# Gated cross-attention and quantised feed-forward: rounding of both weight matrices moved, drain and head reordered, unread transposes added

### What is the reference?

```python
x = x + jnp.tanh(g_xattn[0]) * _L0_xattn_ref(_layernorm(x, axis=-1), ctx_1024, itok, Wq, Wkv, Wo)
x = x + jnp.tanh(g_ffn[0]) * _L0_ffn_ref(_layernorm(x, axis=-1), W_in, b_in, W_out, b_out)

def _L0_ffn_ref(x, W_in, b_in, W_out, b_out):
    W_in_sim = quantize_w8_per(W_in, axis=0)
    W_out_sim = quantize_w8_per(W_out, axis=1)
    x_sim = quantize_a16(x)                 # one scale: 32767 / max|x| over the whole tensor
    hidden = gelu(x_sim @ W_in_sim + b_in)
    hidden_sim = quantize_a16(hidden)       # one scale over the whole tensor
    return hidden_sim @ W_out_sim + b_out

def quantize_w8_per(w, axis):
    amax = jnp.clip(jnp.max(jnp.abs(w), axis=axis, keepdims=True), 1e-08, None)
    scale = 127.0 / amax
    w_q = jnp.clip(jnp.round(w * scale), -128.0, 127.0) / scale
```

### What was edited?

- Output weights: the rounding to integers (eight pieces) and the copy to 16-bit floats go from VectorE, after the first expansion group, to ScalarE in steps 10 to 15; their maxima and scales go from steps 13 to 15 to steps 7 to 9.
- Input weights: the transposes, maximum, rounding and transposes back of the first half go ahead of the last pair's output projection; ScalarE rounds that half before it copies the last pair's attention output.
- Drain: pair 14's transposed attention output goes to another PSUM bank; the last transpose of normalised tokens comes after the matmul that spreads the maximum of x; the second-normalisation statistics of pairs 1, 11 and 13 go to VectorE and those of pairs 4 and 5 to ScalarE.
- Unread transposes of the identity stand at TensorE's waits at the start, in the drain, and before the contraction.
- Head and steps: the order of several pieces of work is changed on TensorE, VectorE and ScalarE; one pair's first-normalisation statistics move from VectorE to ScalarE.

```diff
-        LN2_ACT = (1, 10, 11, 12, 13)
+        LN2_ACT = (4, 5, 10, 12)
...
+            def round_wout(m):
+                act.wait_ge(s_woutsc, 1)
+                for f in range(2 * m, 2 * m + 2):
+                    ins = act.activation(wout_i16[:, f, :], wout_ld[:, f, :], ACT.Copy, scale=sc_wout[:, f:f + 1])
+                ins.then_inc(s_woutr, 1)
+            def keep_wout8(m):
+                act.wait_ge(s_woutr, 2 * m + 2)
+                copy(wout8[:, 4 * m:4 * m + 4, :], wout_i16[:, 4 * m:4 * m + 4, :]).then_inc(s_wout8, 1)
...
+                if ROUND_AT.get(i, 6) < 4:
+                    round_wout(ROUND_AT[i])
+                elif i in ROUND_AT:
+                    keep_wout8(ROUND_AT[i] - 4)
...
+            ROUND_AT = {10: 0, 11: 1, 12: 2, 13: 3, 14: 4, 15: 5}
...
             exp(NP - 1, 1)
-            sums2(NP - 3, 1)
-            squares2(NP - 3, 1)
-            evac_oT(NP - 2, 0, ps_k[:, 0:512])
+            evac_oT(NP - 2, 0, ps_w)
             var_eps(NP - 3, 1)
+            evac_xn2T(NP - 5, 1)
             norm2(NP - 4, 0)
+            round_win(0)
             evac_oT(NP - 1, 1, ps_q)
             var_eps(NP - 2, 0)
             norm2(NP - 3, 1)
-            evac_xn2T(NP - 5, 1)
+            evac_xn2T(NP - 4, 0)
             norm2(NP - 2, 0)
             var_eps(NP - 1, 1)
-            evac_xn2T(NP - 4, 0)
             evac_xn2T(NP - 3, 1)
             norm2(NP - 1, 1)
+            keep_win8(0)
             evac_xn2T(NP - 2, 0)
-            round_win(0)
-            keep_win8(0)
             evac_xn2T(NP - 1, 1)
...
             queries(0, 0)
-            pe.wait_ge(s_kvscale, 1)
-            weight_T(ps_v[:, 512:1024], wo_ld, s_wo, 16, s_woTp)
...
             gather_v(0, 0)
+            gather_k(0, 1)
             queries(1, 1)
-            gather_k(0, 1)
...
-            transpose_xn2(NP - 5, 1, (s_oT, NP - 2))
             pe.wait_ge(s_q, NP)
             spread(ps_q[:, 0:P], s_wrow, s_wall)
-            transpose_o(NP - 2, 0, (s_prod, 2 * NP), ps_k[:, 0:512])
+            pe.wait_ge(s_win, 16)
+            pe.wait_ge(s_prod, 2 * NP)
+            win_T(0)
+            transpose_xn2(NP - 5, 1, (s_oT, NP - 2))
+            transpose_o(NP - 2, 0, (s_p, NP), ps_w)
             attn_out(NP - 2, 0)
             pe.wait_ge(s_rel, 1)
             transpose_o(NP - 1, 1, (s_q, NP), ps_q)
-            pe.wait_ge(s_win, 16)
-            pe.wait_ge(s_oT, NP - 1)
-            win_T(0)
-            attn_out(NP - 1, 1)
-            transpose_xn2(NP - 4, 0, (s_xn2T, NP - 4))
             pe.wait_ge(s_lastpv, 1)
             win_T(1)
+            transpose_xn2(NP - 4, 0, (s_xn2T, NP - 4))
+            attn_out(NP - 1, 1)
+            pe.wait_ge(s_oT, NP - 1)
+            win_back(0)
             transpose_xn2(NP - 3, 1, (s_xn2T, NP - 3))
+            pe.wait_ge(s_x1, NP)
+            idle_work(ps_y, 4)
             transpose_xn2(NP - 2, 0, (s_xn2T, NP - 2))
-            transpose_xn2(NP - 1, 1, (s_xn2T, NP - 1))
             pe.wait_ge(s_oT, NP)
             spread(ps_q[:, 0:P], s_xall, s_qxr)
-            pe.wait_ge(s_p, NP)
-            win_back(0)
-            pe.wait_ge(s_xn2T, NP)
-
+            pe.wait_ge(s_x1, NP)
+            idle_work(ps_y, 4)
+            transpose_xn2(NP - 1, 1, (s_xn2T, NP - 1))
+            pe.wait_ge(s_x1, NP)
+            idle_work(ps_y, 4)
...
+            pe.wait_ge(s_h, NG * FC - FC + 2)
+            idle_work(bank01[:, 0:512], 20)
             pe.wait_ge(s_h, NG * FC)
             spread(bank01[:, 0:P], s_hall, s_qhr)
-            pe.wait_ge(s_wout8, 1)
+            pe.wait_ge(s_wout8, 2)
+            idle_work(bank23[:, 0:512], 16)
...
-            WOUT_AT = (13, 14)
+            WOUT_AT = (7, 8)
...
+            wout_ratio()
             softmax_end(NP - 1, 1)
             residual(NP - 3, 1)
-            wout_ratio()
+            weigh_last(NP - 1, 1)
+            stats2(NP - 3, 1)
             norm_bias(NP - 4, 0)
-            weigh_last(NP - 1, 1)
+            aggregate(NP - 3, 1)
+            win_amax(0)
+            win_levels(0)
             residual(NP - 2, 0)
...
-            for f in range(FC):
-                ins = dve.tensor_scalar(w_i16[:, f, :], wout_ld[:, f, :], sc_wout[:, f:f + 1], None, ALU.mult)
-            link(ins)
-            dve.tensor_copy(wout8[:], w_i16[:]).then_inc(s_wout8, 1)
```

More of the change, by code:

```diff
@@ L137, in flamingo_kernel @@
         ctxT = pre2_r.put("ctxT", [P, C, NB * U], F32)
+        wkv_at = (pre2_r.at + 31) // 32 * 32
         wkvT = pre2_r.put("wkvT", [P, C, 2 * D], F32)
@@ L148, in flamingo_kernel @@
         win_f16 = pre2_r.put("win_f16", [P, FC, D], F16)
+        wout_i16 = Region(wkv_at, 2 * FC * D).put("wout_i16", [P, FC, D], I16)
         seg_t = keep_r.put("seg_t", [P, NT], I32)
@@ L192, in flamingo_kernel @@
         s_wout8, s_rel = sem("wout8_ready"), sem("wout_row_ratio")
+        s_woutsc, s_woutr = sem("wout_scales_ready"), sem("wout_rounded")
         s_tanh = sem("tanh_ready")
@@ L312, in inv_std1 @@
                 if n < 3:
-                    pool.wait_ge(s_mv1, (1, 2, 4)[n])
+                    pool.wait_ge(s_mv1, n + 1)
                     pool.tensor_tensor(ve1[:, at], mv1[:, at, 1], consts[:, 0:at.stop - at.start], ALU.add).then_inc(s_ve1, 1)
                 else:
-                    pool.wait_ge(s_ssq1, 4 * n - 8)
+                    pool.wait_ge(s_ssq1, 4 * n - 11)
                     pool.tensor_scalar(ve1[:, at], ssq1[:, at], 1.0 / D, LN_EPS, ALU.mult, ALU.add).then_inc(s_ve1, 1)
@@ L348, in step @@
                         b = INV_AT.index((i, t)) + 1
-                        inv_std1(b + 2, slice(b * TB, (b + 1) * TB))
+                        inv_std1(b + 3, slice(b * TB, (b + 1) * TB))
                     if 2 <= i < NP + 2 - t:
@@ L353, in step @@
                     inv_std2(i - 4, k)
-            INV_AT = ((4, 0), (8, 0), (12, 0))
+            INV_AT = ((4, 0), (7, 1), (11, 1))
             pool.wait_ge(s_const, 3)
@@ L358, in _ @@
             inv_std1(1, slice(2, 4))
-            inv_std1(2, slice(4, TB))
+            inv_std1(2, slice(4, 6))
+            inv_std1(3, slice(6, TB))
             for i in range(2, NP + 4):
@@ L485, in evac_q @@
                 b = u // (TB // 2)
-                act.wait_ge(s_rstd1, b + 3 if b else min(u, 2) + 1)
+                act.wait_ge(s_rstd1, b + 4 if b else u + 1)
                 for t in range(2):
@@ L497, in sums1 @@
             def sums1(j):
-                at = slice(TB + 2 * j, TB + 2 * j + 2)
+                at = slice(TB - 2 + 2 * j, TB + 2 * j)
                 act.wait_ge(s_x[at.start // TB], 16)
@@ L564, in step @@
                     squares1(FIRST1[i])
+                if on(6):
+                    evac_xn2T(i - 6, k)
+                if i in KV_AT:
+                    kv_high(KV_AT[i])
                 if on(1):
                     copy_v(i - 1, 0)
[L567 to L570, removed]
                 if i in SECOND1:
                     sums1(SECOND1[i])
+                if on(4) and on_act(i - 4):
+                    sums2(i - 4, k)
+                if i == 3:
+                    act.wait_ge(s_gate, 48)
+                    act.activation(tanhs[:], gates[:], ACT.Tanh).then_inc(s_tanh, 1)
                 if on(0):
@@ L576, in step @@
                     evac_oT(i - 3, 1 - k)
+                if i in SECOND1:
+                    squares1(SECOND1[i])
+                if ROUND_AT.get(i, 6) < 4:
+                    round_wout(ROUND_AT[i])
+                elif i in ROUND_AT:
+                    keep_wout8(ROUND_AT[i] - 4)
                 if on(5):
                     norm2(i - 5, 1 - k)
[L579 to L585, removed]
                 if on(4) and on_act(i - 4):
                     squares2(i - 4, k)
+                if on(4):
+                    var_eps(i - 4, k)
                 if on(1) and i < NP:
                     copy_v(i - 1, 1)
[L590 to L595, removed]
+            ROUND_AT = {10: 0, 11: 1, 12: 2, 13: 3, 14: 4, 15: 5}
+            FIRST1 = {2: 1, 3: 3, 4: 4, 5: 6, 6: 7, 7: 8, 9: 10, 11: 11}
+            SECOND1 = {2: 2, 4: 5, 7: 9, 11: 12}
             first_xT()
@@ L598, in _ @@
             kv_high(0)
+            sums1(0)
             evac_q(0, 0)
@@ L601, in _ @@
             evac_xT(1, 1)
+            squares1(0)
             copy_v(0, 0)
@@ L689, in _, with idle_work @@
         def _(pe):
-            def idle_work(n):
+            def idle_work(bank, n):
                 for r in range(n):
-                    pe.transpose(bank01[:, 512 + r % 4 * P:512 + (r % 4 + 1) * P], ident[:], ident[:])
+                    pe.transpose(bank[:, r % 4 * P:(r % 4 + 1) * P], ident[:], ident[:])
             def segments_out(b):
@@ L704, in _ @@
             pe.wait_ge(s_ident, 2)
-            idle_work(8)
+            idle_work(bank01[:, 512:1024], 14)
             pe.wait_ge(s_ctx, 32)
@@ L821, in step @@
                     gather_k(i - 1, 0)
-                if on(1):
```

(72 more changed lines are left out.)

### Where does the old version spend its time?

One profiled execution on the slowest core, in us unless ns is written; L12 is line 12 of the kernel. 1 busy time (PEld: TensorE's weight loads), 2 busy tenths in 40 slices (PEclk: granted clock), 3 DMA queues, 4 the chain that ended last, 5 costly groups with the idle time before them and its releaser, 6 DMA issues.

```text
span 321.8 us, 6003 instructions
## 1 busy us (share of the span) xinstructions
PE 284.7 (88%) x1851; PEld 214.5 (67%) x1851; DVE 280.4 (87%) x532; ACT 248.5 (77%) x500; POOL 167.0 (52%) x148
## 2 busy tenths in 40 slices
PE   5999999899999997979779578949999599999994
PEld 4686787787778886868558434414444268888883
DVE  0799999899998997999988953999999699999992
ACT  2569788989699957685774758956899699999990
POOL 1116899999999999999793020205325001111111
PEclk9999999999999999998876859998999959999999
DMA  7992210000000000000000001001221001554446
GB/s 215 336 399 82 67 55 8 2 1 3 0 3 0 0 3 0 2 1 2 0 2 0 0 3 65 30 36 65 85 113 65 0 0 10 95 92 69 65 65 131
DMA packets 7606, 17.46 MB, mean 54 GB/s; under 512 B 1414, under 2 KB 3918, under 8 KB 7198
## 3 DMA queue, kind: packets, MB, share of 16 engines
q1 hardware_dynamic: 5167, 12.80, 10.9%
q0 software_dynamic: 1008, 3.67, 7.4%
q10 hardware_dynamic: 1407, 0.69, 0.7%
HBM read 7.82 MB, written 7.86 MB: 49 GB/s over the span
## 4 chain that ended last, share of the span: by engine, by line
PE 49%; DVE 17%; POOL 16%; ACT 9%; issue 5%; DMA 2%; ACTq 0%; DVEq 0%; POOLq 0%
PE bank L975 18%; PE bank L945 14%; POOL vsel L336 7%; PE bank L776 6%; POOL vsel L339 5%; PE bank L756 5%; DVE prod L1048 3%; POOL o L343 2%; DVE hmax L1351 2%; PE bank L734 2%; DVE bank L1054 2%; DMA bin_ld<-in_L_ffn_b_in_dram 2%; DVE w_i L1368 1%; POOL rstd L327 1%; ACT vsel L461 1%
## 5 line engine op out<-in xcount | busy, mean ns | idle before, releaser
L756 PE MATMUL bank<-kvtab,onehot 80*128 80x256 f16 x512 | 66.1, 278 | 5.7 <-ACT vsel L461 4.7
L336 POOL TENSOR_TENSOR vsel<-vsel,pr 128x1024 f32<-128x1024 f32 x31 | 59.9, 1932 | 1.6 <-DVE pr L1084 1.2
L756 PEld LDWEIGHTS bank<-kvtab,onehot 80*128 80x128 bf16 x512 | 50.1, 99 | 15.6 <-ACT vsel L461 5.5
L945 PE MATMUL bank<-xhi,win 128*128 128x512 f16 x128 | 50.6, 396 | 6.9 <-DVE xlo L1346 4.2
L637 ACT ACTIVATE hidden<-bank,bin__58,zscale 128x512 f32 x64 | 47.8, 792 | 9.4 <-PE bank L945 5.8
L945 PE MATMUL bank<-xlo,win 128*128 128x512 f16 x128 | 50.5, 395 | 0.0
L1351 DVE TENSOR_REDUCE hmax<-hidden (+1 forms) x31 | 36.5, 1214 | 11.0 <-ACT hidden L637 10.6
L1411 DVE SCALAR_TENSOR_TENSOR hlo<-hq,rel_wout,hhi 128x512 f16<-128x512 int16 x64 | 45.8, 746 | 0.0
L367 POOL TENSOR_TENSOR xres<-xres,bout 128x1024 f32<-128x1024 f32 x8 | 18.8, 2359 | 49.2 <-DVE xlo L1346 49.2
L1048 DVE TENSOR_TENSOR prod<-bank,q 128x1024 f32<-128x1024 f32 x32 | 38.9, 1216 | 4.2 <-PE bank L756 4.2
L975 PE MATMUL bank<-wout,hhi 128*128 128x256 f16 x256 | 40.1, 281 | 2.2 <-DVE hhi L1403 2.2
(11 more groups left out here) (157 smaller groups left out, 499.7 us busy)
## 6 DMA issues: line engine op xcount, KB each, us to landing
out_dram<-xres SPq DMA_DIRECT2D x7, 512.0 KB, 2.6
out_dram<-y POOLq DMA_DIRECT2D x7, 512.0 KB, 5.4
xres<-in_x_dram SPq DMA_DIRECT2D x3, 1024.0 KB, 16.8
onehot<-onehot SPq DMA_DIRECT2D x9, 160.0 KB, 2.6
xres<-in_x_dram SPq DMA_DIRECT2D x2, 512.0 KB, 7.6
win_ld<-in_L_ffn_W_in_dram SPq DMA_DIRECT2D x1, 1024.0 KB, 13.0
wout_ld<-in_L_ffn_W_out_dram SPq DMA_DIRECT2D x1, 1024.0 KB, 21.1
wkv_ld<-in_L_xattn_Wkv_dram SPq DMA_DIRECT2D x1, 512.0 KB, 5.4
```

What stands on the lines that cost most here:

```text
L336: pool.tensor_tensor(v3, v3, pr[k][:, t].rearrange("p o h -> p (o h)").unsqueeze(2).broadcast_to([P, KW * H, HD]), ALU.mult).then_inc(s_pv, 1)
L756: mm = pe.matmul(dst[:, off * D:(off + 1) * D], onehot[0:U, off, bass.ds(tile * P, P)], kvtab[:, b, part, col:col + D], start=(part == 0), ...
L945: mm = pe.matmul(bank, win8[:, c, f * P:(f + 1) * P], part[k][:, c, :], start=(at == 0), stop=(at == 2 * C - 1))
```

### How long did it take before?

| | before |
|---|---|
| median of 3 runs | 323.54 us (322.74 to 326.47) |
| the profiled execution: time, span of its trace | 323.61 us, 321.8 us |
| busy: PE, DVE, ACT, POOL (share of the span) | 284.7 (88%), 280.4 (87%), 248.5 (77%), 167.0 us (52%) |
| granted TensorE clock, mean | 0.942 |

### What was predicted before the run?

TensorE was taken to pace the first expansion, with GpSimd and VectorE nearly full in the loop. Terms 4.2 + 1 + 1.5 + 1.5 + 1 + 0.5 = 9.7 us, taken as 8.5 off 323.5: 315 us, range 310 to 320.5.

### What happened to the run time?

Change in run time: -3.0%.

The changed kernel took 314.52 us (median of 4; 313.5 to 314.75) against 323.23 us before (median of 4): ratio 0.970, 95% interval 0.965 to 0.975. Its profiled execution took 313.5 us, with a span of 311.3 us against 321.8 us; it is the fastest of the four, so the profiles lie 10.5 us apart and the medians 8.7 us.

A forecast was written before the change was run, and what follows sets the result against it.

The forecast's parts named there:

- The stall: First expansion: TensorE's wait for the third group's low half, behind VectorE's output-weight rounding, mostly goes; 4.2 us gained.
- Better clock for the first expanding matmuls: Start of the expansion: its first matmuls run at a better granted clock after the drain; 1.5 us gained.
- The contraction: Final contraction, late in the kernel: 0.5 us gained.
- The drain: Between loop and expansion: input weights' first-half rounding leaves the end, last transpose falls behind the scale of x; 1 us net.
- The feared delay of the last pair: Drain: rounding ahead of ScalarE's copy of the last pair's attention output may make that copy about 3 us later.
- The loop: Loop's late steps lose the output-weight maxima on VectorE; 1.5 us gained.
- The way to the other side: Loop: early maxima and ScalarE's rounding delay pairs about 4 us, late copy 3 us; about 326.5 us; chance of slower 0.05.
- The head: Start of the kernel: the second key gather goes ahead of the queries; 1 us gained.
- ScalarE's rounding in the loop: Loop: eight roundings cost ScalarE about 3 us, plus two copies; little of that cost expected at the end.

### Why was the prediction right?

The prediction was 315 us; 314.52 us was measured. The main cause of the gain is the one it put first: the rounding of the output weights no longer stands between two groups of the expansion on VectorE. With only that rounding put back there, the kernel took 320.25 us, so it carries 5.7 us of the 8.7 us between the medians (7.2 of 10.5 us between the profiles).

- **The stall, predicted 4.2 us: right mechanism, sized too small.** Taking VectorE's 4.2 us of rounding away took away TensorE's 4.2 us wait for the third group's low half. The expansion from the second half of its first group on fell by 5.7 us, from 55.9 to 50.3 us. Nearly all of the rest is the clock: in the kernel before, the granted clock was 1.00 up to the wait, and behind it six matmuls of 512 columns started 0.43 us apart instead of 0.22 us, about 1.3 us (start us, us, engine, line, operation):

```profile
216.94 0.61 PE L945 MATMUL bank<-xhi,win 128*128 128x512 f16 x1 [4.16 <-DVE xlo L1346]
217.34 0.63 PE L945 MATMUL bank<-xlo,win 128*128 128x512 f16 x1
217.77 0.63 PE L945 MATMUL bank<-xhi,win 128*128 128x512 f16 x1
...
219.78 0.38 PE L945 MATMUL bank<-xlo,win 128*128 128x512 f16 x1
220.00 0.38 PE L945 MATMUL bank<-xhi,win 128*128 128x512 f16 x1
```

These are the 1.2 and the 2.4 GHz level. The Trainium skill ("TensorE: Matmul & The Clock Gate", section "Wait — 56ns, not 53.3ns?") gives 426.7 and 215.7 ns for such matmuls back to back at the two levels; the trace agrees. With the rounding put back it was twelve matmuls instead of six behind a wait as long, so this part of the price differs from kernel to kernel.
- **Better clock for the first expanding matmuls, predicted 1.5 us: right.** The first half group took 5.6 us instead of 7.3 us, with two matmuls at half clock instead of ten. Without the unread transposes in the drain it took 8.2 us. In the five profiles with them it took 5.4 to 6.6 us, in the three without 7.1 to 8.2 us.
- **The contraction, predicted 0.5 us: 1.1 us in the profiles** (62.7 to 61.5 us), 0.8 us of which went when the unread transposes were left out. With three parts undone (the rounding back on VectorE, the first half of the input weights late, no unread transposes) it took 61.5 us all the same, at a granted clock of 0.50 from 257 to 261 us as against 0.53 in the kernel before. So what the unread transposes give here is not settled.
- **The drain, predicted 1 us net: 2.1 us.** From the last residual to the first expanding matmul it fell from 10.1 to 7.6 us, and the last residual came 0.4 us later. The feared delay of the last pair was real but half of the 3 us I gave it: its attention output stood in PSUM at 173.4 us, and ScalarE, busy with the first half of the input weights from 172.4 us, copied it at 174.97 us, 1.5 us later. What the early rounding of that half is worth depends on what stands beside it: put back to the end, it cost 2.4 us behind the last residual and gave back 0.6 us before it; without the unread transposes too, it cost 1.3 us and gave back 1.0 us. With three parts undone the stretch behind the last residual was still 8.6 us instead of 10.1 us. The traces show where these 1.5 us lie. The first half of the weights was ready for TensorE 8.6 us behind the last residual instead of 9.5 us, ScalarE having two copies of transposed tokens ahead of its rounding there instead of three. And the first expanding matmul no longer waits for ScalarE's copy of the last transposed tokens as well, 0.5 us in the kernel before. Neither was undone apart.
- **The loop, predicted 1.5 us: wrong; the last residual came 0.4 us later** (150.7 us after GpSimd's first weighing instead of 150.3 us). The step that failed is that VectorE's lighter last steps would reach the end. They did make the last pair's exponentials ready sooner, 135.8 us after the first weighing instead of 136.9 us. But VectorE now works out the ratio of the output weights' maxima, 1.35 us, ahead of their sum, so it started on the last pair's probabilities at 137.8 us, as against 137.7 us before. The way to the other side that the prediction named, pairs pushed back by the early maxima by 4 us, was partly real too: GpSimd waited 2.0 us for VectorE behind the maxima, at 104 us, and its last full pair left it at 139.3 us instead of 138.4 us. Putting the maxima back into the late steps, with the rounding on VectorE, made the kernel slower, 322.1 us instead of 320.25 us; but there the ratio still stood ahead of the sum, and waited for the maxima, so this is no gain over the kernel before.
- **The head, predicted 1 us: wrong.** The second key gather does come earlier, but VectorE's first probabilities stood at 27.2 us instead of 26.9 us and GpSimd's first weighing began at 27.67 us as against 27.68 us, and at 28.8 to 29.1 us in four other profiles with the changed head. Neither the head's new order nor its unread transposes were undone.
- **ScalarE's rounding in the loop** was 5.7 us of work (3.6 us of rounding, predicted about 3 us, and 2.1 us of copies), and off the path: with and without it GpSimd took 139.34 us from its first weighing to the last full pair.

The total came out near partly by luck: two terms that gave nothing (2.5 us) were made up by what the stall cost above its wait (1.5 us), the drain (1.1 us) and the contraction (0.6 us). The unread transposes and the early first half are small beside the stall: with the first left out the kernel took 316.12 us, with the second put back 316.11 us, and the intervals of both touch the changed kernel's. With both undone and the rounding back on VectorE it took 323.4 us, against 313.43 us for the changed kernel and 323.72 us for the kernel before, taken beside it.

### What carries over to other kernels?

Price a stall of TensorE as the wait plus the matmuls at half clock behind it; here 4.2 us of wait was 5.7 us of time, and 6.8 us when the rounding was put back. One-off work belongs on an engine with slack in an earlier stage: ScalarE took 5.7 us of it at no cost that the stages show, where VectorE's 4.2 us stopped TensorE. At the end of a pipeline follow the last item, not the engine that paced the loop: here GpSimd paced it, and the last pair ended on VectorE and ScalarE, where 1.35 us of VectorE's other work ahead of it used up the 1.1 us gained before.

### What did the runs show of the hardware?

A few small VectorE operations took as long as GpSimd's operation beside them. The ratio on 128x8 numbers took 1.35 us in the changed kernel, and its end is that of GpSimd's weighing, as the timeline of that kernel shows:

```profile
162.93 1.93 POOL L339 TENSOR_TENSOR vsel<-vsel,pr 128x1024 f32<-128x1024 f32 x1
...
163.54 1.35 DVE L1308 TENSOR_SCALAR rel_wout<-amax_wout,top_wout 128x8 f32<-128x8 f32 x1
164.80 0.28 DVE L1102 TENSOR_REDUCE ssum<-bank 128x32 f32<-128x128 f32 x1
164.94 1.26 POOL L342 TENSOR_TENSOR vsel<-vsel 128x512 f32<-128x512 f32 x1
```

In the kernel before it took 1.90 us, beside a weighing of 1.94 us that ended with it. With the maxima late again (and the rounding on VectorE) the same operation fell where one of GpSimd's ended, at 166.76 us, and took 0.23 us:

```profile
165.49 1.27 POOL L342 TENSOR_TENSOR vsel<-vsel 128x512 f32<-128x512 f32 x1
...
166.68 0.23 DVE L1304 TENSOR_SCALAR rel_wout<-amax_wout,top_wout 128x8 f32<-128x8 f32 x1
```

The Trainium skill ("SBUF — State Buffer", section "Who interferes with whom") says that VectorE in its two-port mode and GpSimd share a port pair that one instruction holds to its end, and that the other is blocked. The rows agree with it: 1.35 us beside GpSimd's operation, 0.23 us at the end of one. That this operation runs in the two-port mode no run shows.
